# Ten filler products left out of TensorE's program between attention and experts

### Which function is being tuned?

```python
# x: (16, 128, 256), ctx: (16, 128, 128), all float32
x = x + attention(layernorm(x))              # 16 heads of 128, causal, bias per key
x = x + cross_attention(layernorm(x), ctx)   # 16 heads, RMS-normed queries and keys
h = layernorm(x)                             # (the reference calls the block on layernorm(x))
...
logits = h @ router_w.T                      # 64 experts
probs = softmax(logits); top_vals, top_idx = top_k(probs, 8)
top_vals = top_vals / sum(top_vals)
for e in range(64):                          # every expert on every token, weighted
    g, u = split(h @ gate_up_proj[e].T)
    acc += (silu(g) * u @ down_proj[e].T) * comb[:, e]
shared = sigmoid(h @ gate_w.T) * (silu(h @ sg.T) * (h @ su.T)) @ sd.T
x = x + acc + shared
```

### What was edited?

The call of `keep_clock` in TensorE's program goes. The other calls keep their order, and the other engines' programs are untouched; no wait and no semaphore is changed.

```diff
                 turn(15), turn(16), output(13), logits(0), values(15), values(16), output(14), output(15), output(16), turn_weights(0)
-                keep_clock(10, s_ps[1]), turn_rows("rows3", 1), ups_begin(), logits(1), ups_end(), gates(0), gates(1), turn_weights(1), ups(1)
-                share(0), table(), gates(2), ups(2)
+                turn_rows("rows3", 1), ups_begin(), logits(1), ups_end(), gates(0), gates(1), turn_weights(1), ups(1), share(0), table(), gates(2)
+                ups(2)
```

### What did one profiled run look like?

One profiled execution on the slowest core, in us unless ns is written; L12 is line 12 of the kernel. 1 busy time (PEld: TensorE's weight loads), 2 busy tenths in 40 slices (PEclk: granted clock), 3 DMA queues, 4 the chain that ended last, 5 costly groups with the idle time before them and its releaser, 6 DMA issues.

```text
span 207.0 us, 4080 instructions; the slowest of 8 cores (205.8 to 207.0 us)
## 1 busy us (share of the span) xinstructions
PE 196.8 (95%) x1452; PEld 181.7 (88%) x1452; DVE 153.2 (74%) x293; ACT 134.1 (65%) x313; POOL 105.6 (51%) x96
## 2 busy tenths in 40 slices
PE   0999989999999899999999999899999999999994
PEld 0699879887998788888889999899999999999993
DVE  0426599999998784888888767767877687888661
ACT  2268658997879757689999655376675466654520
POOL 1173323585276197374946432946666565677200
PEclk9999999999999999999999999999999999999999
DMA  4899995853310000450003099726499998210001
GB/s 123 257 333 313 318 296 107 295 180 100 93 62 0 3 0 0 118 201 3 3 0 120 35 288 269 298 74 159 135 211 370 263 249 293 54 30 25 2 3 51
DMA packets 11061, 29.68 MB, mean 143 GB/s; under 512 B 1248, under 2 KB 5536, under 8 KB 11040
## 3 DMA queue, kind: packets, MB, share of 16 engines
q1 hardware_dynamic: 10752, 29.30, 47.4%
q10 hardware_dynamic: 288, 0.11, 0.2%
HBM read 29.08 MB, written 0.33 MB: 142 GB/s over the span
## 4 chain that ended last, share of the span: by engine, by line
PE 78%; DVE 14%; ACT 3%; DMA 2%; issue 1%; POOL 0%; DVEq 0%; ACTq 0%
PE bank L117 20%; PE bank L119 19%; PE bank L118 19%; PE bank L1047 4%; PE bank L1131 3%; PE bank L1061 3%; PE bank L966 2%; DVE s_woL L690 2%; DMA s_X<-x 2%; PE bank L1254 2%; ACT s_probs L547 2%; DVE s_nmax L719 1%; PE bank L1020 1%; DVE s_sums L749 1%; PE bank L1259 1%
## 5 line engine op out<-in xcount | busy, mean ns | idle before, releaser
L459 POOL TENSOR_TENSOR s_probs<-s_probs,s_rinv 128x512 f32<-128x512 f32 (+1 forms) x17 | 16.8, 991 | 24.7 <-DVE s_rinv L723 24.7
L465 POOL TENSOR_TENSOR s_item_rstd<-s_item_var,s_neghalf 128x4 f32<-128x4 f32 x16 | 16.1, 1009 | 11.6 <-DVE s_item_var L751 11.3
L615 ACT ACTIVATE s_silu<-bank 128x512 f32<-128x512 f32 x16 | 9.4, 595 | 18.9 <-PE bank L119 18.9
L117 PE MATMUL bank<-s_wdnH,s_innerL 128*128 128x256 f32 x64 | 18.2, 285 | 0.0
L118 PE MATMUL bank<-s_wdnL,s_innerH 128*128 128x256 f32 x64 | 18.1, 283 | 0.0
L119 PE MATMUL bank<-s_wdnH,s_innerH 128*128 128x256 f32 x64 | 18.1, 283 | 0.0
L805 DVE TENSOR_TENSOR s_act<-bank,s_silu 128x512 f32<-128x512 f32 x16 | 11.0, 689 | 9.0 <-PE bank L119 8.9
L817 DVE TENSOR_TENSOR bank<-s_act,s_shares 128x512 f32<-128x512 f32 x13 | 15.5, 1196 | 0.5 <-DMA s_shares<-weight_table 0.5
L798 DVE TENSOR_TENSOR s_wdnL<-s_raw,s_wdnH 128x512 fp32r<-128x512 f32 x16 | 14.8, 926 | 1.1 <-ACT s_wdnH L593 1.1
L475 POOL TENSOR_TENSOR s_wgu3L<-s_raw,s_wgu3H 128x512 fp32r<-128x512 f32 x8 | 11.5, 1462 | 6.6 <-ACT s_wgu3H L586 6.6
L475 POOL TENSOR_TENSOR s_wgu1L<-s_raw,s_wgu1H 128x512 fp32r<-128x512 f32 x8 | 11.7, 1487 | 5.2 <-ACT s_wgu1H L586 5.2
(11 more groups left out here) (251 smaller groups left out, 769.7 us busy)
## 6 DMA issues: line engine op xcount, KB each, us to landing
s_raw<-experts SPq DMA_DIRECT2D x16, 768.0 KB, 9.3
s_stage<-attn SPq DMA_DIRECT2D x17, 512.0 KB, 8.4
s_stage<-fold SPq DMA_DIRECT2D x8, 384.0 KB, 3.4
s_shares<-weight_table SPq DMA_DIRECT2D x8, 384.0 KB, 10.8
s_X<-x SPq DMA_DIRECT2D x1, 256.0 KB, 3.9
s_stage<-ctx SPq DMA_DIRECT2D x1, 256.0 KB, 4.9
s_raw<-shared SPq DMA_DIRECT2D x1, 256.0 KB, 5.8
s_shares<-weight_table SPq DMA_DIRECT2D x2, 128.0 KB, 3.0
```

Source lines behind the costliest of these rows:

```text
L117: nc.tensor.matmul(out, ll, rh, start=start, stop=False, skip_group_check=True)
L459: nc.gpsimd.tensor_tensor(probs, probs, unit_slot("rinv", u)[:, heads_of(i)].unsqueeze(2).to_broadcast(list(probs.shape)), ALU.mult).then_ ...
L465: nc.gpsimd.tensor_tensor(item_slot("item_rstd", r), item_slot("item_var", r), s["neghalf"][:], ALU.pow).then_inc(sem["item_rstd_ready"], 1)
```

### How fast was the old version?

| what | value |
|---|---|
| time, median of 3 runs | 209.91 us (209.6 to 210.17) |
| the profiled execution: its own time | 208.86 us |
| the profiled execution: span of the slowest core | 207.0 us (cores 205.8 to 207.0) |
| TensorE matmul busy | 196.8 us, 95% of the span |
| VectorE busy | 153.2 us, 74% |
| ScalarE busy | 134.1 us, 65% |
| GpSimd busy | 105.6 us, 51% |
| chain that ended last | TensorE 78%, VectorE 14% |

### Did it help?

Run time went up by 1.5%.

With the ten products taken out the kernel takes 212.56 us (median of 4, 212.06 to 213.66), against 209.75 us before (208.94 to 210.17). The ratio is 1.0146, 95% interval 1.0121 to 1.0172: about 3 us slower. The profiled execution took 212.29 us, its slowest core 210.4 us against 207.0. In some executions of the kernels measured further down, and of the kernel before beside them, the cores of one die ran at a mean clock of 0.81 to 0.89 and the time was 12 us or more longer; ratios, intervals and counts of cores leave these out, while the medians include them and are higher for it by 0.2 us at most.

A forecast was written before the change was run, and what follows sets the result against it. TensorE was taken to bound the kernel on both sides of the turn, with the second sequence's normalisation ending last at the turn itself. Sum: 209.9 - 0.05 + 2.1 = 212.0 us; predicted 211.8 us, range 209.4 to 213.1.

The forecast's parts named there:

- No direct gain: At the turn, taking out the products takes 2.4 us of busy time off TensorE, about 0 to 0.1 us off the path.
- The clock falls: At the turn, about 2.8 us of idleness in 3.2 lowers TensorE's clock; slower 0.53, about 2.1 us lost.
- One core is enough: The time is that of the slowest of eight cores, so one core whose clock falls at the turn loses the 2.1 us.
- The price, 2.1 us a fall: After the turn, about 4.3 us of products run at half rate, 2.1 us lost where TensorE has no slack.
- The prediction's own rival: At the turn, two transposes and a gap barely over 2 us keep every core's clock up; 209.9 us, within 0.3% 0.37.
- The other rival: From the experiments: products count wherever done in the stage, clock no part; at most 212.6 us with them earlier; no chance given.

### Why was the prediction right, and where its price was off?

**The kernel got slower because TensorE's clock fell from 2.4 to 1.2 GHz around the turn to the experts.** The ten products had filled a wait of TensorE for the normalised rows of the second sequence. Without them it idles for 2.12 us, does the two transposes, and idles for 0.56 us more. On the slowest core of the profiled execution the granted clock then reads 0.50 for about 6.8 us, and the work from the first expert product to the third pair of experts takes 9.75 us instead of 7.16: 2.59 us lost. Behind it the kernel takes the same 66.4 us as before. Cores of the same execution that kept the clock took 7.16 to 7.18 us for this work, those with a short fall 8.45 and 8.46, those with a full one 9.55 to 9.99.

- **No direct gain.** The prediction put it at 0 to 0.1 us, since the transposes behind the products wait for VectorE's normalised rows. Right: from the turn of the routing weights to the transposes it is 2.39 us before and after, on all cores to 0.01. The products had filled a wait to its end and not beyond.
- **The clock falls.** The prediction held it a little likelier than not (0.53), since no stretch of the trace before was as empty, and said that this trace could not show whether the clock survives. That the way came out right is thus partly luck. The clock fell on 28 of 32 cores in four executions. The Trainium skill, TensorE: Matmul & The Clock Gate, Part 1, says that "the default state is throttled, and activity releases the throttle". The traces agree as far as that goes: 0.50 behind the idle turn on most cores, 1.00 on all with it filled.
- **One core is enough.** Right. With two products put into the 0.56 us wait behind the transposes, in one execution a single core lost the clock fully and one in part; the slowest was the first, at 209.2 us with the other seven at 207.0 or less, and the execution took 211.1 us.
- **The price, 2.1 us a fall.** Right in kind, off in both factors. The prediction took 4.3 us of products at half rate. It had this from the start of the kernel, where it read sixteen records at 0.27 us each as the spacing of 1.2 GHz, and the later 0.12 us as that of 2.4. The reading was wrong, for it mixes two kinds of product. The sixteen are plain float32 products, and most of them ran at the fast clock: only the first three are slow (they start at 9.17, 9.73 and 10.16 us, the fourth at 10.54), and the others follow 0.22 us apart. By the median, 379 ns, they are as fast as records of the same kind in the middle of the kernel:

```profile
L966 PE MATMUL bank<-s_x_whole,s_stage x16: 379/379/767, 9.2 to 13.1; 128*128 128x256 f32 x16
L1020 PE MATMUL bank<-s_stage x32: 378/379/483, 37.5 to 66.2; 128*128 128x256 f32 x32
```

So those rows support neither factor. At the turn the clock stayed low on the slowest core for about 6.8 us, 6.2 of them with products, and a microsecond at the low clock cost less than the half: the expert products of 256 columns start 0.21 us apart instead of 0.12, a factor of 1.8, and 2.59 / 6.22 = 0.42 us are lost per microsecond. The two errors work against each other, and that the price came near is partly luck. It was 2.4 to 2.8 us on a fully fallen core and 1.3 us on one that fell for 3.4 us. In each of the four executions the slowest core was a fully fallen one, and the kernel lost 2.8 us between the medians (212.56 against 209.75), where the prediction's sum put 2.05 us on top of the 209.9 us then known (212.0) and its forecast was 211.8 us.
- **The rivals.** The prediction's own rival was that the idleness is too short to matter and the time stays at 209.9 us (0.37 for a time within 0.3%). It did not come. Even with five of the ten products left, 1.00 us idle and then 0.56, the clock fell on 17 of 64 cores, each time for a short time, and the kernel took 210.33 us, a ratio of 1.0039; in a further execution of 212.59 us one core fell fully. The other rival is that the products count wherever they are done. The same ten done ahead of the last two outputs of cross-attention, so that the turn stays idle, gave 214.28 us against 209.27: the 2.2 us of the products, now on the path, plus the 2.8 us of the clock, which fell on seven of the eight cores of the traced execution. So it is not enough that they are done; how much of the wait they fill decides.

### What carries over to other kernels?

Products that nobody reads can be worth their place if they lie inside a wait of TensorE and end before what it waits for: here they cost nothing (2.39 us with and without) and saved 2.8 us. Before such work is taken out, or a wait of a microsecond or more is left in a dense stage, read the granted clock of the stage behind it on every core, not on the slowest alone, and not the mean of the kernel: 0.984 in the mean was 6.8 us at 0.50. The same products put ahead of the wait were a plain loss, 5.0 us with the fall that they didn't prevent; no other place was tried.

### What did the runs show of the hardware that was not expected?

- The clock can fall late. With the products out, on core 5 it fell about 1.5 us after TensorE was busy again, and stayed low for 3.4 us of dense products; on core 4 it fell during the second wait and stayed low for 6.8 us; on core 7 it was low in the transposes already (0.58 us instead of 0.41). Cores with the same idle time to 0.01 us fared differently in one execution (7.16, 8.46 and 9.75 us for the same work); why a given core falls or not stays open. The Trainium skill, TensorE: Matmul & The Clock Gate, Part 1, says that the monitor's window is "free-running" and does not start with the kernel. The outcomes side by side fit that, though no run here moves the phase on purpose.
- Short waits were enough: 2.12 us with a second of 0.56 us took the clock nearly always (28 of 32 cores), 1.00 us and 0.56 us in about a quarter of cases (17 of 64). The kernel before, whose longest single wait behind the start is 0.9 us, kept a mean of 0.998 or more on every core in twelve executions.
- The granted clock of the views does not show everything. At the start of the kernel it reads 1.00, but the first six records of plain float32 products of 256 columns start 0.45 us apart in the mean (4.64 to 7.33 us), and from 10.54 us on such records start 0.22 us apart: the first of them ran at the low clock. To tell this from the spacing, one has to compare products of one kind: the products of high and low parts start 0.12 us apart at the fast clock.
